# Pairs converted in two wide additions, counts and sums of a router moved to other engines, and a new order of work, in a kernel of spectral attention and a mixture of experts

### Which function is being tuned?

```python
Q = q @ Wq.T + bq; K = mem @ Wk.T + bk; V = mem @ Wv.T + bv
Qf, Kf, Vf = fft(Q), fft(K), fft(V)            # along the sequence
QK = hamilton(Qf * filt, Kf * filt)
QKV = hamilton(QK, Vf * filt)
x = x + real(ifft(QKV))
...
tokens = layer_norm(layernorm(x))
logits = tokens @ gate.T
top1 = argmax(logits)
weight = softmax(logits)[top1]                 # 1 / sum of exp(logits - max)
rank = number of earlier tokens of the same expert
slot = rank where rank < CAPACITY
h = gelu(dispatch @ wi)
out = residual + weight * (h @ wo)[top1, slot]
```

### Which lines change?

The conversion of a pair becomes two additions of 512 columns. For this ScalarE copies, out of both halves, the parts x and z and no longer the whole real half, and one of them negated, in two copies of 256 columns. ScalarE's exponentials of the router are four, one for each block of tokens, and each also gives its sum. TensorE first puts the counts so far into PSUM by a product with the identity, and adds the ranks to them; VectorE then copies the new counts. Each engine's body has a new order and is cut between two rounds at another place; GpSimd's `scatter` and SyncE's `store` come one round later.

```diff
-            re_buf = [sb(f"re{i}", [P, DIM]) for i in (0, 1)]
+            turned = [sb(f"turned{i}", [P, 2, 2, P]) for i in (0, 1)]
...
-            SUMS, STAT1, STAT2, CONV, HAM, UNF, ROUTE, REAL = 8, 15, 12, 24, 30, 8, 17, 15
+            SUMS, STAT1, STAT2, CONV, HAM, UNF, ROUTE, REAL = 8, 15, 12, 12, 30, 8, 15, 15
...
-                            wait(pe, conv, b * CONV + (k - 1) * 4)
+                            wait(pe, conv, b * CONV + (k - 1) * 2)
...
                         pe.wait_ge(route, b * ROUTE + 7)
+                        so_far = running[:]
+                        nc.tensor.matmul(odd_ps[:, 0:(ROWT + 1) * EXPERTS], eye[:],
+                                         bass.AP(so_far.tensor, so_far.offset, [list(so_far.ap[0]), [0, ROWT + 1], [1, EXPERTS]]),
+                                         start=True, stop=True, skip_group_check=True)
                         for t in range(ROWT + 1):
                             o = odd_ps[:, t * EXPERTS:(t + 1) * EXPERTS]
                             for u in range(t):
-                                last = nc.tensor.matmul(o, ones[:], onehot[:, u, :], start=(u == 0),
-                                                        stop=(t == ROWT and u == t - 1))
+                                last = nc.tensor.matmul(o, ones[:], onehot[:, u, :], start=False, stop=True,
+                                                        skip_group_check=True)
                             if t < ROWT:
-                                nc.tensor.matmul(o, tri[:], onehot[:, t, :], start=(t == 0), stop=True)
+                                nc.tensor.matmul(o, tri[:], onehot[:, t, :], start=False, stop=True,
+                                                 skip_group_check=True)
                         last.then_inc(rank_mm, 1)
...
                     def body(b, p):
-                        project(b - 2, 5, 1)
-                        dft(b - 1, 0, 1)
                         remove_high(b - 1, 0, 0)
                         remove_high(b - 1, 0, 1)
                         dft(b - 1, 0, 2)
                         dft(b - 1, 0, 3)
                         remove_high(b - 1, 0, 2)
-                        ranks(b - 4)
                         inverse(b - 3, 0, 0)
                         remove_high(b - 1, 0, 3)
                         dft(b - 1, 1, 0)
@@ -608,34 +610,37 @@
                         dft(b - 1, 1, 2)
                         dft(b - 1, 1, 3)
                         remove_high(b - 1, 1, 2)
+                        inverse(b - 3, 1, 0)
                         remove_high(b - 1, 1, 3)
-                        inverse(b - 3, 1, 0)
                         inverse(b - 3, 1, 1)
+                        project(b - 1, 0, 0)
                         turn(b - 3, 1 - p, 0)
-                        project(b - 1, 0, 0)
                         project(b - 1, 0, 1)
                         turn(b - 3, 1 - p, 1)
                         project(b - 1, 1, 0)
                         project(b - 1, 1, 1)
                         turn(b - 3, 1 - p, 2)
-                        logits(b - 3, 0)
+                        turn(b - 3, 1 - p, 3)
                         project(b - 1, 2, 0)
                         project(b - 1, 2, 1)
-                        turn(b - 3, 1 - p, 3)
+                        logits(b - 3, 0)
                         project(b - 1, 3, 0)
+                        logits(b - 3, 1)
                         project(b - 1, 3, 1)
-                        logits(b - 3, 1)
                         project(b - 1, 4, 0)
+                        dft(b, 0, 0)
                         logits_turn(b - 3)
-                        dft(b, 0, 0)
                         project(b - 1, 4, 1)
                         project(b - 1, 5, 0)
-                    for b in range(7):
+                        project(b - 1, 5, 1)
+                        dft(b, 0, 1)
+                        ranks(b - 3)
+                    for b in range(6):
                         body(b, b % 2)
-                    with pe.Fori(7, 29, 2) as b:
-                        body(b, 1)
-                        body(b + 1, 0)
-                    for b in range(29, BATCH + 4):
+                    with pe.Fori(6, 30, 2) as b:
+                        body(b, 0)
+                        body(b + 1, 1)
+                    for b in range(30, BATCH + 3):
...
-                        wait(act, conv, b * CONV + (k - 1) * 4)
-                        nc.scalar.activation(re_buf[k % 2][:], pair[k % 2][:, 0, :], ACT.Copy).then_inc(re_ready, 1)
+                        wait(act, conv, b * CONV + (k - 1) * 2)
+                        xz = pair[k % 2][:].rearrange("p s (h l e) -> p s h l e", h=2, l=2)[:, :, :, 1]
+                        nc.scalar.activation(turned[k % 2][:, 0], xz[:, 1], ACT.Copy, scale=-1.0).then_inc(re_ready, 1)
+                        nc.scalar.activation(turned[k % 2][:, 1], xz[:, 0], ACT.Copy).then_inc(re_ready, 1)
...
-                        nc.scalar.activation(e_over[:], over[:], ACT.Exp).then_inc(exp_done, 1)
+                        for t in range(ROWT):
+                            nc.scalar.activation(e_over[:, t, :], over[:, t, :], ACT.Exp,
+                                                 accum_out=denom[:, t:t + 1]).then_inc(exp_done, 1)
 
                     def body(b, p):
+                        spectrum_high(b - 1, 0, 2)
                         spectrum_high(b - 1, 0, 3)
                         spectrum_low(b - 1, 0, 2)
                         spectrum_low(b - 1, 0, 3)
-                        real_part(b - 2, 5)
                         spectrum_high(b - 1, 1, 0)
                         spectrum_high(b - 1, 1, 1)
                         spectrum_low(b - 1, 1, 0)
                         spectrum_low(b - 1, 1, 1)
                         spectrum_high(b - 1, 1, 2)
+                        real_part(b - 2, 5)
                         spectrum_high(b - 1, 1, 3)
                         spectrum_low(b - 1, 1, 2)
                         spectrum_low(b - 1, 1, 3)
                         sums_x(b)
                         squares_x(b)
+                        token_block(b - 3, 0)
                         real_part(b - 1, 0)
-                        token_block(b - 3, 0)
                         real_bin(b - 1, 0)
                         sums_x2(b - 3, 1 - p)
                         token_block(b - 3, 1)
@@ -805,22 +815,21 @@
                         real_bin(b - 1, 1)
                         decay(b)
                         squares_x2(b - 3, 1 - p)
+                        real_part(b - 1, 2)
+                        real_bin(b - 1, 2)
                         token_block(b - 3, 2)
-                        real_part(b - 1, 2)
                         token_block(b - 3, 3)
-                        real_bin(b - 1, 2)
                         logistic(b)
+                        logits_out(b - 3)
                         real_part(b - 1, 3)
-                        logits_out(b - 3)
                         base_of(b - 3, 1 - p)
                         q_of(b)
+                        real_part(b - 1, 4)
                         spectrum_high(b, 0, 0)
-                        real_part(b - 1, 4)
                         spectrum_high(b, 0, 1)
                         spectrum_low(b, 0, 0)
                         exps(b - 3)
                         spectrum_low(b, 0, 1)
-                        spectrum_high(b, 0, 2)
...
+                        scales1(b - 1)
+                        scatter(b - 5, 1 - p)
+                        real_bins(b - 2)
                         mean1(b)
                         stats1(b)
                         mean2(b - 3)
                         start1(b)
                         stats2(b - 3, 1 - p)
-                        scales1(b)
-                        scatter(b - 4, p)
-                        real_bins(b - 1)
...
-                            dve.wait_ge(re_ready, b * 6 + k + 1)
+                            dve.wait_ge(re_ready, b * 12 + k * 2 + 2)
                         dst = s1[tile] if which == 0 else s2[which - 1]
-                        re = re_buf[k % 2][:].rearrange("p (h l e) -> p h l e", h=2, l=2)
-                        im = pair[k % 2][:, 1, :].rearrange("p (h l e) -> p h l e", h=2, l=2)
-                        a_b, d_c = dst[:, :, 0:2, :], down(dst, 3)
-                        wy_re, xz_re, wy_im, xz_im = re[:, :, 0], re[:, :, 1], im[:, :, 0], im[:, :, 1]
-
-                        v.tensor_tensor(a_b[:, 0], wy_re, xz_im, ALU.subtract).then_inc(conv, 1)
-                        v.tensor_tensor(a_b[:, 1], xz_re, wy_im, ALU.add).then_inc(conv, 1)
-                        v.tensor_tensor(d_c[0], wy_re, xz_im, ALU.add).then_inc(conv, 1)
-                        v.tensor_tensor(d_c[1], wy_im, xz_re, ALU.subtract).then_inc(conv, 1)
+                        if which:
+                            user = {1: 4, 2: 5, 4: 1, 5: 2}[k]
+                            wait(dve, ham, (b - (k < 3)) * HAM + HAM_AT[user] + 2)
```

(63 more changed lines are left out.)

### What did one profiled run look like?

One profiled execution on the slowest core, in us unless ns is written; L12 is line 12 of the kernel. 1 busy time (PEld: TensorE's weight loads), 2 busy tenths in 40 slices (PEclk: granted clock), 3 DMA queues, 4 the chain that ended last, 5 costly groups with the idle time before them and its releaser, 6 DMA issues. The chain is left out here.

```text
span 3427.8 us, 48342 instructions
## 1 busy us (share of the span) xinstructions
PE 3286.5 (96%) x15568; PEld 2597.8 (76%) x15568; DVE 2571.6 (75%) x3633; ACT 1736.4 (51%) x3206; POOL 1422.2 (41%) x1608
## 2 busy tenths in 40 slices
PE   6999999999999999999999589999999999999998
PEld 5777777777777777777777368888888888888886
DVE  5999999999999999999999744444444444444443
ACT  5666666665666666665665343333333333333332
POOL 3476767677776767677775500000000000000000
PEclk9999999999999999999999789999999999999999
DMA  6432222222121222212120233333333333333231
GB/s 223 149 100 75 88 74 66 75 69 86 62 86 62 87 74 70 99 54 85 62 100 26 75 131 103 111 123 113 122 124 117 117 123 107 103 111 112 98 111 37
DMA packets 223855, 326.63 MB, mean 95 GB/s; under 512 B 37104, under 2 KB 103024, under 8 KB 223728
## 3 DMA queue, kind: packets, MB, share of 16 engines
q1 hardware_dynamic: 208368, 307.85, 26.7%
q0 software_dynamic: 15360, 16.99, 1.4%
HBM read 256.70 MB, written 101.97 MB: 105 GB/s over the span
## 5 line engine op out<-in xcount | busy, mean ns | idle before, releaser
L1330 POOL TENSOR_TENSOR tally<-tally,unit 1x1 f32<-1x1 f32 x16 | 2.9, 180 | 1349.9 <-DVE mixed L1522 1349.9
L1449 ACT ACTIVATE act<-hid_ps 128x512 f32<-128x512 f32 x256 | 153.1, 598 | 797.6 <-PE hid_ps L1376 795.6
L1510 DVE CAST act_h<-act 128x512 fp32r<-128x512 f32 x256 | 109.2, 427 | 523.3 <-ACT act L1449 512.7
L1376 PE MATMUL hid_ps<-tok_h,w_h 128*128 128x512 f32 x1024 | 405.2, 396 | 0.5 <-issue 0.3
L1376 PE MATMUL hid_ps<-tok_l,w_h 128*128 128x512 f32 x1024 | 399.1, 390 | 0.0
L1392 PE MATMUL out_ps<-w_l,act_h 128*128 128x512 f32 x1024 | 398.6, 389 | 0.0
L1376 PE MATMUL hid_ps<-tok_h,w_l 128*128 128x512 f32 x1024 | 398.5, 389 | 0.0
L1391 PE MATMUL out_ps<-w_h,act_l 128*128 128x512 f32 x1024 | 398.3, 389 | 0.0
L1390 PE MATMUL out_ps<-w_h,act_h 128*128 128x512 f32 x1024 | 398.3, 389 | 0.0
L1504 DVE TENSOR_TENSOR w_l<-w_raw,w_h 128x2048 fp32r<-128x2048 f32 x128 | 293.4, 2293 | 91.1 <-ACT w_h L1443 88.2
L1443 ACT ACTIVATE w_h<-w_raw 128x2048 fp32r<-128x2048 f32 x128 | 244.5, 1911 | 9.5 <-PEq L311 9.5
(11 more groups left out here) (196 smaller groups left out, 8692.1 us busy)
## 6 DMA issues: line engine op xcount, KB each, us to landing
w_raw<-in_L_ffn_wi SPq DMA_DIRECT2D x128, 512.0 KB, 3.7
w_raw<-in_L_ffn_wo SPq DMA_DIRECT2D x128, 512.0 KB, 4.6
w_raw<-in_x SPq DMA_DIRECT2D x32, 1024.0 KB, 5.2
w_raw<-in_ctx SPq DMA_DIRECT2D x32, 1024.0 KB, 5.1
x_res<-in_x SPq DMA_DIRECT2D x31, 1024.0 KB
out<-x_res SPq DMA_DIRECT2D x31, 1024.0 KB
slots<-rows SPq DMA_DIRECT2D x4, 4160.0 KB, 15.7
got<-slots SPq DMA_DIRECT2D x15, 1040.0 KB, 7.4
```

The costliest lines, as they stand in the source:

```text
L1330: nc.gpsimd.tensor_tensor(tally[:], tally[:], unit[:], ALU.add).then_inc(tallied, 1)
L1376: last = nc.tensor.matmul(hid_ps[i % 2][:], a[:, c, :], b[:, c, :], start=first_, stop=last_)
L1449: nc.scalar.activation(act32[i % 2][:], hid_ps[i % 2][:], ACT.Gelu).then_inc(gelu, 1)
L1510: v.tensor_copy(act_h[i % 4][:], act32[i % 2][:]).then_inc(ah_ready, 1)
```

### How long did it take before?

| | |
|---|---|
| time, median of 3 | 3428.69 us (3428.37 to 3429.37) |
| the profiled execution | 3429.64 us, span 3427.8 us |
| TensorE busy | 3286.5 us (96%) |
| VectorE busy | 2571.6 us (75%) |
| ScalarE busy | 1736.4 us (51%) |
| GpSimd busy | 1422.2 us (41%) |

### Did it help?

Run time stayed within half a per cent, down by 0.22%.

The changed kernel takes 3422.05 us (3420.33 to 3425.47, 15 runs) against 3429.37 us for the kernel before on the same chip: a ratio of 0.9978, with a 95% interval of 0.9972 to 0.9985. That is 7.3 us faster, where 35 us were forecast.

A forecast was written before the change was run, and what follows sets the result against it. VectorE bounds the 59.2 us body; after it saves 2.0 us, TensorE bounds at 57.7. With a few tenths of waits the body is 58.1 us, 1.1 less; over 32 sequences 35 us, giving 3394 us, range 3370 to 3418.

The forecast's parts named there:

- VectorE is the bound: Stage of the sequences: VectorE works 58.3 us of a 59.2 us body, TensorE 57.5, so VectorE bounds before the change.
- The conversion saves 0.28 us a pair, 1.65 us a body: VectorE's conversion: four additions of 256 columns (409 ns each) become two of 512, taken as 0.68 us each.
- The router saves 0.35 us: VectorE's router work loses the sum of exponentials (168 ns) and the addition of running counts (177 ns).
- The new order only takes waits away: Order of the engines' bodies: it should remove TensorE's short waits rather than add to them; no cost was given.
- TensorE takes over near 57.7 us: With VectorE down to 57.2 us a body, TensorE becomes the bound, needing 57.7 us if it never waits.
- The 0.2 us for its added matmul: TensorE's body: one small matmul is added, estimated at 0.2 us.
- ScalarE's added work is off the path: ScalarE's copies and router exponentials add an estimated 1.2 + 1.4 us to 37.4 us a body, without setting the time.
- the strongest way to the other side: ScalarE's longer copies come late, VectorE waits over 2 us a body, time 3440 us; chance of slower 0.06.

### Why was the prediction wrong?

The prediction said 3394 us, 35 us less than before, from VectorE needing 2.0 us less in a body (one round of the loop over the sequences) of 59.2. The direction was right; the body became 58.90 us, only 0.38 us shorter, and the time 3422.05 us (ratio 0.9978, 0.9972 to 0.9985). The main cause has two halves of about the same size: the wider conversion saved VectorE 0.76 us a body and not 1.65, and the new order of work, for which no cost was put down, took about 0.86 us.

- **VectorE is the bound: right.** Between 400 and 1800 us it was busy 1380.87 of 1400 us before and 1379.03 after. With the conversion alone put back in the changed kernel, the body grew by as much as the conversion takes more: 59.69 us, and 3443.2 us in all.
- **The conversion saves 0.28 us a pair, 1.65 us a body: the mis-sized term.** It was worked out from recorded durations, 0.409 and 0.68 us. The next instruction starts about 0.08 us before such a duration ends. From start to start 256 columns take 0.333 us and 512 take 0.60, so a pair saves 0.13 us and a body 0.76. Putting the conversion back cost 0.79 us a body and 21 us in all. The Trainium skill, "Vector Engine (DVE) Microarchitecture Reference", section "Measured stream behaviour on trn2", gives 1.0417 ns a column and some 75 ns for each instruction once they overlap in the queue; by that, as an estimate, 256 columns take 0.342 us and 512 take 0.608, a saving of 0.15 us a pair. The trace agrees, with 0.333 and 0.60.
- **The router saves 0.35 us: right for the two operations that went, but the body did not get it.** They took 0.41 us from start to start. In the same chain of small operations that turns ranks into slots, the last two, `far` and `slot_i`, grew from 273 to 518 ns and from 204 to 418, and the whole chain stayed at 1.86 us against 1.85. With GpSimd's products for frequency bins 0 and 256 left out, and nothing of VectorE changed, `far` took 169 ns, `slot_i` 162 and the addition into the input buffer 1220 instead of 1413; the kernel took 3380.0 us. So GpSimd stretches them. In balance over all of VectorE's groups this stretching is about 0.4 us a body larger in the changed kernel. The Trainium skill, "SBUF — State Buffer", section "Who interferes with whom", says that a VectorE instruction with two inputs in SBUF, or one in a 2-port mode, contends with GpSimd and that a `tensor_reduce` does not. The trace agrees: products and folds with both inputs in SBUF are stretched, while the conversion with one input in PSUM, which in the kernel before ran beside GpSimd's work for the bins at 1023 us (four additions of 0.41 us each, as elsewhere), and the reduction beside `far` (186 ns before and after) are not.
- **The new order only takes waits away: wrong, and this is the main cause together with the mis-sized conversion.** It did end most of TensorE's wait for a pair, 18.4 to 2.6 us in 1400, and two thirds of its wait for ScalarE, 21.5 to 7.4. But it put four more instructions of VectorE right behind the one that their semaphore waits for, each 0.12 us longer from start to start, 0.47 us a body, and it changed which of them run beside GpSimd's products for the bins: with conversion and router as changed but the old order of work, the addition into the input buffer took a mean of 1308 ns and `far` 180, in the changed kernel 1413 and 518. The kernel in the old order took 3408.35 us, 13.7 us less than with the new one; the kernel before with the new order alone took 3466.01 us and 0.69 us a body more, though 12 us of that time lie in the stage of the experts and stay unexplained. Keeping the new order and swapping two pairs of calls on VectorE, so that three of those neighbours are apart, took 3394.0 us with a body of 57.98: 0.35 us from the neighbours and most of the other 0.57 from GpSimd, whose products for the bins then met other instructions. GpSimd itself had no new order: it runs the same instructions in the same sequence before and after.
- **TensorE takes over near 57.7 us: about right as a number, but not reached by the change.** At 58.90 us a body TensorE still waited, 0.65 us for VectorE's additions into `rows` and 0.3 for ScalarE. Its own bound is seen in the kernel without GpSimd's products for the bins: 57.54 us a body, busy 1392.6 of 1400, no wait for VectorE. The 0.2 us for its added matmul stood on no row; they fit into this. With conversion and router as changed in the old order TensorE held the body too, at 58.53 us, of which it waited 0.9 for ScalarE. With the neighbours apart (57.98) it still waited for VectorE's conversion of one pair, which costs it 0.43 us a body. That this kernel takes exactly the predicted 3394 us is chance.
- **ScalarE's added work is off the path: right.** Its two copies of 383 and 381 ns and four exponentials of 196 ns with their reads made it 34 us busier in 1400, 1.2 us a body where 2.6 were put down, and VectorE never waited for it, so the strongest way to the other side did not come.

The sum from the trace, a body: 0.76 us for the conversion and 0.48 for the router (0.41 for the two operations, the rest from shorter ones beside them) are 1.24 saved; 0.47 went to waits between neighbours and about 0.4 to GpSimd, which leaves 0.38. GpSimd's term is not measured by itself: it is the balance of VectorE's groups after the other three. Over 31 bodies the profiled executions gained 9.0 us, of which 4.5 were lost again where the loop fills (first regrouping at 98.2 us instead of 95.1) and empties.

### What carries over to other kernels?

On an engine that runs without gaps, price an instruction by the distance from its start to the next start, not by its duration: the difference of some 0.08 us counts for each instruction and made a fusion look twice as good as it was. Before a new order is taken, list which instructions come to stand right behind the one that they wait for, needed or not, and look at which ones run while GpSimd works on SBUF; on a full engine both are paid in every round. A loop body that is cut at another place is not a new order: compare what runs around the cut before expecting anything of it. When several edits come at once, run each alone: the sum of a good one and a bad one looks like a small success.

### What was not expected of the hardware?

- An instruction of VectorE that waits for the one right before it costs 0.12 us more than one with another between: 0.45 us against 0.33 for 256 columns, 0.72 against 0.60 for 512.
- GpSimd and VectorE slow each other by a lot for tiny operations. Beside VectorE's products of 2.28 us each, GpSimd's additions of 4 columns, 0.20 us at other times, took up to 2.1 us. The rows are of GpSimd's timeline in the kernel before:

```profile
1004.00 2.12 POOL L885 TENSOR_TENSOR st<-st,level 128x4 f32<-128x4 f32 x1
1006.20 2.12 POOL L886 TENSOR_TENSOR st<-st,pos 128x4 f32<-128x4 f32 x1
1008.40 0.20 POOL L887 TENSOR_TENSOR q_scale<-st 128x4 f32<-128x4 f32 x1
```

- A swap of two pairs of calls, with the same instructions and data, moved the time by 28 us, nearly four times what the whole change did, although it gave TensorE a new wait of 0.43 us a body.
